# Graph network of four layers: the gates of a node's own rows computed by two row halves of TensorE, with their biases laid into PSUM by ScalarE

## The diff under test

The four products of 66 rows and 450 columns per block become four of 64 rows and 384 columns. Their weights `hT` and their columns lie alternately in partitions 0 to 63 and 64 to 127, and consecutive products write different PSUM banks. The bias rows are gone: ScalarE copies a row of 450 biases into the four banks before the products, which accumulate on it. Each bank is written by one bf16 product of TensorE first (`open_banks`, once). The four turns are plain float32 products with the identity matrix, to the two halves of PSUM's partitions in turn, so that the copy to `hT` is 128 x 256 instead of 64 x 512. The gates' columns are reordered, the weights take 1896 columns instead of 1512, and a second row of biases (450 columns) is loaded and added once in pass 0.

```diff
-NODE = 4 * D + 2
-GATES = NODE + G3
+N_RZ, N_HN, E_HN, E_RZ, E_IN, SCORE = 0, 2 * D, 3 * D, 4 * D, 6 * D, 7 * D
+HID = 6 * D
+GATES = SCORE + 2
...
-           ("dN", P, 32), ("haug", D + 2, GATES), ("wg", D, 2 * D), ("a2", D, 2), ("wn", D, G3))
+           ("dN", P, 32), ("whid", P, HID), ("gbias", P, GATES), ("wg", D, 2 * D), ("a2", D, 2), ("wn", D, G3))
...
-        hT = sb("hT", [D + 2, BLK])
+        hT = sb("hT", [P, IT // 2, P])
...
+        bias_more = T1[:].rearrange("p t g -> p (t g)")[:, 0:GATES]
...
                     sp.dma_start(W[:], weights).then_inc(w_loaded, 16)
+                    sp.dma_start(bias_more, biases).then_inc(w_loaded, 16)
...
             def weight_products():
-                pe.wait_ge(w_loaded, 16)
+                pe.wait_ge(w_loaded, 32)
...
+            def open_banks(lo, hi):
+
+                for bank in range(lo, hi):
+                    ins = pe.matmul(PS[:, bank, 0:GATES], tally[:, 1, 0:P], tally[:, 1, 0:GATES], start=True, stop=True)
+                ins.then_inc(banks_opened, 1)
+
             def turn_h3(b, bank):
                 for it in range(IT):
-                    ins = pe.transpose(PS[0:D, bank, it * P:(it + 1) * P], H3[:, b * IT + it, :], ident[:])
+                    half = slice(D * (it % 2), D * (it % 2) + D)
+                    ins = pe.matmul(PS[half, bank, it // 2 * P:(it // 2 + 1) * P], H3[:, b * IT + it, :], ident[:],
+                                    start=True, stop=True)
                 ins.then_inc(hT_made, 1)
 
             def hidden_gates(b):
+                pe.wait_ge(bias_put, b + 1)
                 pe.wait_ge(hT_saved, b + 1)
-                if b > 0:
-                    pe.wait_ge(pn_ready, b)
                 for it in range(IT):
-                    pe.matmul(G4[:, it, 0:GATES], hT[:, it * P:(it + 1) * P], haug_sb, start=True, stop=False,
+                    half = slice(D * (it % 2), D * (it % 2) + D)
+                    pe.matmul(G4[:, it, 0:HID], hT[half, it // 2, :], whid_sb[half, :], start=False, stop=False,
                               skip_group_check=True)
 
             def gates_above(b):
                 pe.wait_ge(acc_saved, 2 * NB + 2 * b + 2)
                 for it in range(IT):
-                    ins = pe.matmul(G4[:, it, D:D + EV], saved[:, 1, it * P:(it + 1) * P], we1_sb,
+                    ins = pe.matmul(G4[:, it, E_RZ:E_RZ + EV], saved[:, 1, it * P:(it + 1) * P], we1_sb,
...
                             pe.wait_ge(rows_ready, 2 * NB)
+                            open_banks(4, 8)
                         turn_h3(b, 0)
...
+            def put_bias(v, G, n):
+                if v > 0:
+                    act.wait_ge(pn_ready, v)
+                else:
+                    act.wait_ge(banks_opened, 1)
+                nc.scalar.copy(G[:, :, 0:GATES], gbias_sb.rearrange("p (o g) -> p o g", o=1).to_broadcast([P, n, GATES]))\
+                    .then_inc(bias_put, 1)
+
             def save_hT(b, bank):
                 act.wait_ge(hT_made, b + 1)
-                if b > 0:
-                    act.wait_ge(pn_ready, b)
-                nc.scalar.copy(hT[0:D, :], PS[0:D, bank, :]).then_inc(hT_saved, 1)
+                nc.scalar.copy(hT[:], PS[:, bank, 0:IT // 2 * P].rearrange("p (k n) -> p k n", n=P)).then_inc(hT_saved, 1)
 
             def a1(v, G, n):
                 act.wait_ge(v_ready, v + 1)
                 nc.scalar.activation(E[:, 0:n, :], V[:, 0:n, :], ACT.Exp)
-                nc.scalar.activation(TH[:, 0, 0:n, :], G[:, :, D:3 * D], ACT.Tanh, scale=0.5).then_inc(e_ready, 1)
+                nc.scalar.activation(TH[:, 0, 0:n, :], G[:, :, E_RZ:E_RZ + 2 * D], ACT.Tanh, scale=0.5).then_inc(e_ready, 1)
...
                         a4(b - 1, IT)
+                    put_bias(b, G4, IT)
                     save_hT(b, 0)
...
             act.drain()
+            act.wait_ge(prod_taken, 1)
             either_way(act, lambda below: pass2_below() if below else pass2())
...
                 dve.wait_ge(prod_made, 1)
+                dve.tensor_tensor(gbias_sb, gbias_sb, bias_more, ALU.add)
...
-            dve.memset(hT[:], 1.0)
...
+    w_e, w_n = a["L3_gnn_w_hh_e"].T, a["L3_gnn_w_hh_n"].T
+    whid = np.concatenate([w_n, w_e[:, 2 * D:], w_e[:, :2 * D]], axis=1)
+    bias = np.zeros((2, GATES), f32)
+    for lo, rows_, cell in ((N_RZ, slice(0, 2 * D), "n"), (E_RZ, slice(0, 2 * D), "e")):
+        bias[0, lo:lo + 2 * D] = a[f"L3_gnn_b_ih_{cell}"][rows_]
+        bias[1, lo:lo + 2 * D] = a[f"L3_gnn_b_hh_{cell}"][rows_]
+    for lo, name in ((N_HN, "b_hh_n"), (E_HN, "b_hh_e"), (E_IN, "b_ih_e")):
+        bias[0, lo:lo + D] = a[f"L3_gnn_{name}"][2 * D:]
...
-        "dN": np.diagonal(a["adj"]).reshape(RT, P).T, "haug": haug,
+        "dN": np.diagonal(a["adj"]).reshape(RT, P).T, "whid": twice(whid), "gbias": rows(bias[0]),
...
+        "biases": rows(bias[1]),
```

More of the change, by code:

```diff
@@ L75, in ring_plan, with gnn_stack @@
     return uses, loads
-def gnn_stack(nc, x, at, weights, out):
+def gnn_stack(nc, x, at, weights, biases, out):
     NB, UN = at.shape[0], at.shape[1]
@@ L134, in gnn_stack @@
         W = sb("W", [P, wwidth])
-        bd1_sb, w2s_sb, we1_sb, we2_sb, b2_sb, b_in_sb, dN, haug_sb, wg_sb, a2_sb, wn_sb = (
+        bd1_sb, w2s_sb, we1_sb, we2_sb, b2_sb, b_in_sb, dN, whid_sb, gbias_sb, wg_sb, a2_sb, wn_sb = (
             W[0:parts, lo:hi] for parts, lo, hi in wcols.values())
@@ L185, in gnn_stack @@
         diag_cleared = sem("diag_cleared")
+        banks_opened = sem("banks_opened")
+        bias_put = sem("bias_put")
         hT_made = sem("hT_made")
@@ L436, in tail3 @@
                 cols = slice(it * P, (it + 1) * P)
-                pe.wait_ge(pn_ready, v)
+                half = slice(D * (it % 2), D * (it % 2) + D)
+                pe.wait_ge(bias_put, v + 1)
                 G = G1[:, 0, :]
-                pe.matmul(G[:, 0:GATES], hT[:, cols], haug_sb, start=True, stop=False, skip_group_check=True)
-                pe.matmul(G[:, D:D + EV], saved[:, 1, cols], we1_sb, start=False, stop=False, skip_group_check=True)
-                pe.matmul(G[:, D:D + EV], saved[:, 2, cols], we2_sb, start=False, stop=True, skip_group_check=True)
+                pe.matmul(G[:, 0:HID], hT[half, it // 2, :], whid_sb[half, :], start=False, stop=False, skip_group_check=True)
+                pe.matmul(G[:, E_RZ:E_RZ + EV], saved[:, 1, cols], we1_sb, start=False, stop=False, skip_group_check=True)
+                pe.matmul(G[:, E_RZ:E_RZ + EV], saved[:, 2, cols], we2_sb, start=False, stop=True, skip_group_check=True)
                 pe.matmul(U1[:, G3:2 * G3], saved[:, 3, cols], v2_sb[:], start=True, stop=True)
@@ L448, in pass2_below @@
                 pe.wait_ge(rows_ready, 2 * NB)
+                open_banks(6, 7)
                 for k in range(PER):
@@ L557, in pass2_below @@
                         nc.scalar.copy(saved[:, k, :], PS[:, bank, :]).then_inc(acc_saved, 1)
-                    act.wait_ge(hT_made, b + 1)
-                    nc.scalar.copy(hT[0:D, :], PS[0:D, REST, :]).then_inc(hT_saved, 1)
+                    save_hT(b, REST)
                     for it in range(IT):
                         v = b * IT + it
+                        put_bias(v, G1, 1)
                         a1(v, G1, 1)
@@ L729, in d1 @@
                 dve.wait_ge(tail_ready, 2 * NB + v + 1)
-                ev = G[:, :, 4 * D:4 * D + 2]
+                ev = G[:, :, SCORE:SCORE + 2]
                 dve.tensor_scalar(V[:, 0:n, 0:2], ev, ALPHA, None, ALU.mult)
@@ L757, in d3 @@
                     dve.drain()
-                dve.tensor_tensor(T1[:, 0:n, 0:2 * D], T1[:, 0:n, 0:2 * D], G[:, :, NODE + D:NODE + 3 * D], ALU.add).then_inc(g_ready, 1)
+                dve.tensor_tensor(T1[:, 0:n, 0:2 * D], T1[:, 0:n, 0:2 * D], G[:, :, N_RZ:N_RZ + 2 * D], ALU.add).then_inc(g_ready, 1)
                 dve.tensor_tensor(T1[:, 0:n, 2 * D:G3], T1[:, 0:n, 2 * D:G3],
@@ L763, in d4 @@
                 dve.wait_ge(r_ready, v + 1)
-                for k, hn in ((0, G[:, :, 0:D]), (1, G[:, :, NODE:NODE + D])):
+                for k, hn in ((0, G[:, :, E_HN:E_HN + D]), (1, G[:, :, N_HN:N_HN + D])):
                     dve.scalar_tensor_tensor(RH[:, k, 0:n, :], TH[:, k, 0:n, 0:D], 1.0, hn, ALU.add, ALU.mult)
@@ L767, in d4 @@
                 dve.scalar_tensor_tensor(PN[:, 1, 0:n, :], RH[:, 1, 0:n, :], 0.5, T1[:, 0:n, 2 * D:G3], ALU.mult, ALU.add)
-                dve.scalar_tensor_tensor(PN[:, 0, 0:n, :], RH[:, 0, 0:n, :], 0.5, G[:, :, 3 * D:4 * D], ALU.mult, ALU.add)\
+                dve.scalar_tensor_tensor(PN[:, 0, 0:n, :], RH[:, 0, 0:n, :], 0.5, G[:, :, E_IN:E_IN + D], ALU.mult, ALU.add)\
                     .then_inc(pn_ready, 1)
@@ L908 @@
     bd1[D:, D:] = a["L1_gnn_weight"]
-    haug = np.zeros((D + 2, GATES), f32)
-    for base, k, cols in ((0, "e", "rzn"), (NODE, "n", "rz")):
-        whh, bih, bhh = a[f"L3_gnn_w_hh_{k}"], a[f"L3_gnn_b_ih_{k}"], a[f"L3_gnn_b_hh_{k}"]
-        haug[:D, base:base + D] = whh[2 * D:].T
```

(8 more changed lines are left out.)

## What the kernel has to compute

```python
h = relu(layernorm(x)); x = x + (1 - 0.1*h - 0.01*sum(h * (adj @ h), axis=1))
h = relu(layernorm(x)); x = x + (adj @ h) @ W1
h = relu(layernorm(x)); x = x + adj @ (h @ W2) + b2
h = relu(layernorm(x)); x = x + L3(h, adj)

def L3(h, adj):                      # A = adj without its diagonal d
    support = concat([(A > 0) @ h, (A < 0) @ h], axis=1)
    edge = gru_cell(support, h, w_ih_e, w_hh_e, b_ih_e, b_hh_e)
    # gat(): scores from (A > 0) @ hw and (A < 0) @ hw, softmax per row, times A, times hw = h @ W_gat
    node = gru_cell(gat(h, A, A, W_gat, a_gat), h, w_ih_n, w_hh_n, b_ih_n, b_hh_n)
    return d[:, None] * edge + d[:, None] * node

def gru_cell(x, h, w_ih, w_hh, b_ih, b_hh):
    ir, iz, inn = split(x @ w_ih.T + b_ih);  hr, hz, hn = split(h @ w_hh.T + b_hh)
    r = sigmoid(ir + hr);  z = sigmoid(iz + hz);  n = tanh(inn + r * hn)
    return (1 - z) * n + z * h
```

## The kernel as it stood

| | us |
|---|---|
| time, median of 3 runs (650.52 to 650.77) | 650.7 |
| the profiled execution: its own time | 650.37 |
| the profiled execution: span of the core | 648.2 |
| PE busy | 590.8 (91%) |
| DVE busy | 394.7 (61%) |
| ACT busy | 188.6 (29%) |
| line 375, gates of own rows, busy | 26.3 |

### Profiler output for the unedited kernel

How to read it: one execution, slowest core, us unless ns; L and a number is a source line. 1 busy time by engine, 2 the same in 40 slices (tenths; PEclk the granted TensorE clock), 3 DMA queues, 4 the chain that set the end, 5 groups by cost and what they waited for, 6 DMA issues and landing times.

```text
span 648.2 us, 6126 instructions
## 1 busy us (share of the span) xinstructions
PE 590.8 (91%) x2182; PEld 266.0 (41%) x2182; DVE 394.7 (61%) x696; ACT 188.6 (29%) x261; POOL 19.7 (3%) x46
## 2 busy tenths in 40 slices
PE   2768999999999999999887977999999999999991
PEld 0323444444444444333222322454545455454540
DVE  6889999793021979348894212638465664846544
ACT  1019757548483754000000000012122120212212
POOL 0000000000000000000000000000100110011000
PEclk9798999999999999999999999999999999999996
DMA  8927797789787600699999994588696888876000
GB/s 333 433 123 276 294 396 305 285 314 345 296 306 293 229 30 0 246 431 427 428 411 372 432 429 199 215 303 293 255 373 253 297 314 313 292 262 252 1 9 8
DMA packets 13379, 179.48 MB, mean 277 GB/s; under 512 B 1568, under 2 KB 1568, under 8 KB 2720
## 3 DMA queue, kind: packets, MB, share of 16 engines
q1 hardware_dynamic: 12960, 177.99, 70.3%
q0 software_dynamic: 384, 1.05, 0.4%
HBM read 177.98 MB, written 1.05 MB: 276 GB/s over the span
## 4 chain that ended last, share of the span: by engine, by line
PE 72%; DVE 13%; DMA 8%; ACT 4%; issue 1%; DVEq 1%; ACTq 0%; SPq 0%; POOL 0%
PE PS L328 29%; PE PS L406 18%; PE PS L426 9%; DMA ring<-in_at 7%; PE PS L351 6%; DVE tally L639 5%; PE PS L375 4%; ACT PS L498 2%; PE PS L381 2%; PE PS L289 2%; PE PS L387 1%; DVE st L604 1%; DVE work L602 1%; DVE work L600 1%; DVE st L596 1%
## 5 line engine op out<-in xcount | busy, mean ns | idle before, releaser
L328 PE MATMUL PS<-ring,H_buf 128*128 128x512 f32 x512 | 229.7, 609 | 22.2 <-DVE H_buf L610 22.2
L328 PEld LDWEIGHTS PS<-ring,H_buf 128*128 128x128 f32 x512 | 98.8, 195 | 146.7 <-issue 146.7
L351 PE MATMUL PS<-ring,H_buf 128*64 128x512 f32 x512 | 117.1, 604 | 17.3 <-DMA ring<-in_at 17.3
L639 DVE SCALAR_TENSOR_TENSOR tally<-ring,tally 128x2048 bf16<-128x2048 f32 x56 | 128.4, 2292 | 4.6
L498 ACT ACTIVATE PS<-ring 128x2048 f32<-128x2048 f32 x64 | 120.4, 1882 | 5.2
L406 PE MATMUL PS<-ring,H_buf 128*64 128x512 f32 x512 | 117.1, 599 | 1.1 <-issue 1.1
L726 DVE TENSOR_SCALAR pos<-ring 128x1024 fp32r<-128x1024 f32 x128 | 81.4, 691 | 43.5 <-PE PS L426 37.3
L351 PEld LDWEIGHTS PS<-ring,H_buf 128*64 128x64 f32 x512 | 34.9, 138 | 91.3 <-issue 59.8
L426 PE MATMUL PS<-pos,H3HL 128*128 128x512 f32 x256 | 69.4, 413 | 0.0
L406 PEld LDWEIGHTS PS<-ring,H_buf 128*64 128x64 f32 x512 | 33.9, 136 | 67.3 <-issue 67.2
L426 PEld LDWEIGHTS PS<-pos,H3HL 128*128 128x128 f32 x256 | 46.7, 188 | 18.5 <-issue 9.5
(11 more groups left out here) (91 smaller groups left out, 295.1 us busy)
## 6 DMA issues: line engine op xcount, KB each, us to landing
ring<-in_at SPq DMA_DIRECT2D x83, 2048.0 KB, 9.6
ring<-in_at SPq DMA_DIRECT2D x4, 512.0 KB, 7.6
out<-X POOLq DMA_DIRECT2D x8, 128.0 KB, 4.8
X<-in_x SPq DMA_DIRECT2D x1, 768.0 KB, 6.2
W<-in_weights SPq DMA_DIRECT2D x1, 756.0 KB, 14.3
X<-in_x SPq DMA_DIRECT2D x1, 256.0 KB, 3.0
```

The source lines that it names most:

```text
L328: ins = pe.matmul(PS[:, 4 + b % 2, :], H01[:, c, :], ring[:, slot, k, :], start=c == 0, stop=c == RT - 1)
L351: ins = pe.matmul(PS[half, 4 + i % 2, :], H2[:, c, :], ring[:, slot, q, :], start=j == 0 and q < 2, stop=j == UN - 1 and q >= UC - 2)
L639: ins = dve.scalar_tensor_tensor(tally4[:], A, 0.0, tally4[:], ALU.is_gt, ALU.add)
```

## Measured

Change in run time: -1.7%.

| | before | after |
|---|---|---|
| time, median of 4 runs, us | 650.74 (650.52 to 651.57) | 640.71 (640.35 to 642.33) |
| the profiled execution: its own time, us | 650.37 | 640.35 |
| the profiled execution: span, us | 648.2 | 638.2 |
| mean granted TensorE clock | 0.979 | 0.983 |

The account below looks back on a forecast made before the run. TensorE's chain of waits was taken to bound pass 2. From 650.7 us, gates -11.8, turns +0.8 and opening banks +0.75 gave 640.5; 641.0 was forecast, allowing for ring loads, range 638.0 to 647.0, faster 0.92.

Parts of the forecast that it names:

- gates, with the extra of the products behind them: Pass 2 gate products in two row halves: 1.75 us a block instead of 3.22, 11.8 less in eight blocks.
- turns, with the extra behind: Pass 2, turns as plain products in halves: 0.65 us for 0.56, 0.1 more a block, 0.8 in eight.
- opening the banks: First writing of the four PSUM banks by TensorE: costs about 0.75 us, once.
- copying the biases: Pass 2: ScalarE's copy, about 1.65 us, fits its 1.86 us wait before the copy of the turns; free.
- loading more weights and biases: The larger weights load while VectorE's norms set the time; free.
- waits for a ring load: A faster TensorE may meet a ring load now and then; forecast 641.0 us instead of the summed 640.5.
- TensorE sets the end in pass 2: Pass 2's chain of waits is TensorE's, ScalarE and VectorE wait for it; TensorE time saved there comes off the total.
- the rate of the column halves: Line 406's 16 records of 512 columns in 3.58 us, 0.224 each; expected of row halves too, gates 1.34 us.
- Fewer columns: Gates of 384 instead of 450 columns, one after the other: 2.75 us a block instead of 3.22.
- its 0.4: Gates, per block: 0.4 us more for filling the halves and for the change to whole-array products behind them.
- The way to a slower kernel that was named: Pass 2: row halves one after another (2.75 us), shape changes 0.3 each, turns 0.89; +0.46 a block, about 655; slower 0.04.

## Afterwards

### Why the prediction was right, and which of its steps were off

The time was forecast at 641.0 us, from 650.7, and is 640.71. The main cause is the one that was named: the gate products run side by side in the two halves of the array's rows. The same products with the same 384 columns took 2.77 us a block when all lay in one half and take 1.49 in two; that is 1.28 x 8 = 10.2 us, as much as the whole gain of 10.0. With the halves given up and the turns left as transposes the kernel took 651.3 us beside 651.7 of the kernel before on that chip, a ratio of 1.0000 (0.9985 to 1.0014): fewer columns, no bias rows and biases by ScalarE gave by themselves nothing that the times could tell from zero.

Step by step, a block (us):

| step | forecast | measured |
|---|---|---|
| gates, with the extra of the products behind them | 3.22 to 1.75 | 3.22 to 1.49 + 0.21 = 1.70 |
| turns, with the extra behind | 0.56 to 0.65 | 0.56 to 0.44 + 0.22 = 0.66 |
| opening the banks, once | 0.75 | 0.87 |
| copying the biases | free | free |
| loading more weights and biases | free | a wait of VectorE 0.43 longer, once; its cause is open |
| start of pass 2, with that wait | no change | 0.45 later |
| waits for a ring load | 0.5 in all | none |

The terms sum to 640.5, and 0.5 was put on top for ring loads that a faster TensorE might have to wait for. No such wait came. The 0.45 us by which pass 2 started later, which was in no term, filled its place; that the forecast is within 0.3 us of the time is in this part luck.

- **TensorE sets the end in pass 2.** Right. The stretch from the start of pass 2 to the last supports went from 227.2 to 216.9 us, and the chain of waits in it stays TensorE's. The ring's loads kept up: no product of the steady part waited for one.
- **Gates.** The size was right. I had taken the rate of the column halves (0.224 us a record of 512 columns) for the row halves and added 0.4 for their edges. The edges are 0.15 inside the piece (1.49 for the 1.34 of that rate) and 0.21 in the next. But my picture of how two halves fill was wrong, which cost the prediction nothing and one expectation 6 us: I thought that a product could not start before those ahead of it in the program, whatever half they used, so that an order with two products of the lower half first would take 2.3 us. It took 1.50, and two records were under way at once from the start. Since one half alone runs one record at a time, the upper half took its first product while the lower half still had two ahead of it in the program. (The records do not name the half; this is inferred from the two runs.) The Trainium skill, page "TensorE: Matmul & The Clock Gate", section "The mechanism", says that products start and end strictly in the order of the program; for products of two different halves the run with the changed order differs in the start, and the measurement decides.
- **Fewer columns.** In one half the gates go from 3.22 to 2.77, 0.45 a block, as the columns' share of 384/450 gives. But half of it is lost again: the whole-array products behind a 64-row product take 2.04 to 2.07 us, behind one of 66 rows 1.83. It is the same extra behind one half as behind two, so it goes with the return from a 64-row tile to the whole array. In each of the eight blocks the next weight load started with the last 66-row record, but 0.41 us after the last 64-row record. The prediction had this price inside its 0.4. The Trainium skill, page "TensorEngine Tiling (Array Packing)", section "Key Properties", says that a change of tiling mode drains TensorE; the late weight load and the 0.21 to 0.24 us agree with that.
- **Turns.** The sum was right (0.1 more a block, forecast and measured), its parts were not. As plain products in two halves they are quicker than the transposes (0.44 for 0.56), and the loss lies behind them: 2.07 for 1.85. The transposes, although 64 columns wide as well, have no such extra behind them: the next weight load starts with the last of them, and 0.20 us after the last plain record. Only the halves make plain turns bearable; in one half they took 0.87.
- **Biases.** The copy was right, the loading in part. ScalarE's copy takes 1.65 us, as estimated from its 2048-element pass of 1.88, and lies in a wait of ScalarE. Made twice, it left the time at 641.3 us and all pieces of TensorE as they were. The prediction also put the larger load of weights and biases at nothing, because VectorE's norms set the time there. But VectorE stood 0.47 us in front of its first norm step on the second load of `x`, before the change 0.05. It did so in all five kernels that have the change, between 17.8 and 18.1 us, so the wait very likely goes with the change; whether the loads make it is not shown.
- **Opening the banks and the start.** The four bf16 products took 0.87 us and not 0.75. The 0.45 us by which pass 2 starts later was not forecast. 0.30 of it stood at the first products behind the counting, at 64.6 us; this is VectorE's wait, less 0.15 by which the first load of `x` came earlier. (In the four other kernels with the change these products start at 64.7 to 64.8 us, before the change at 64.3.) Another 0.25 arose in front of the branch, and 0.10 were won between. The part at the branch cannot be put down to the change: that piece was 0.89 to 1.40 us in the five kernels that have the change, and 1.15 in the kernel before.

The way to a slower kernel that was named (halves one after the other, changes of shape and dearer turns on top: 0.46 us more a block, about 655 us) came near to what was measured with everything in one half: 656.0 us. A block cost 0.30 more there (-0.45 and +0.24 for the gates, +0.31 and +0.20 for the turns), 2.4 in eight; the opening took 0.87, and pass 2 started 1.6 us later than before the change. That is 4.9 of the 5.2 us between the two spans. The 1.6 was in no term, so the agreement with 655 is partly chance.

### What to carry to other kernels

Here going from 66 to 64 rows on a path that TensorE sets paid only once independent products filled both row halves; with one half empty the gain was 0.21 us a block, 1.7 in all before the opening. Count 0.2 us for each return to whole-array products, which with one half empty ate half of what the fewer columns saved. Consecutive gate products wrote different PSUM banks in every run; gates of two halves in one bank were not tried. If ones rows for a bias are what pushes the depth over 64, an idle ScalarE can lay the bias into PSUM first; here that took TensorE no time, as the copy ended before the products began. When a shape changes, read the piece behind it as well as the piece itself: for the gates and for the turns the loss stood in the next piece.

### What the runs showed of the hardware that was not expected

- Two halves of the array were not held to the program's order between them. With the order lower, lower, upper, upper, two records started within 0.03 us of each other, and the piece took 1.50 us for 1.49 of the alternating order.
- Whole-array products behind a 64-row tile took 0.21 to 0.24 us more than behind a 66-row product, whether one half or both had been in use. The first weight load behind the last 64-row record started 0.41 us after it, behind the last 66-row record at once.
- Plain float32 products that turn four 128 x 64 tiles took 0.87 us in one half of PSUM's partitions and 0.44 in two, transposes 0.56; behind the plain ones the whole-array products took 2.05 to 2.07 us, behind the transposes 1.85.
- The granted clock stood at 0.72 for the 6 us from 64 to 70 us in the executions of the two kernels with everything in one half (that is, at the lower of its two levels, 1.2 GHz, for part of them) and at 1.00 in the other four. From the first products behind the counting, at 64.7 us, to the branch in front of pass 2 they took 1.5 and 1.8 us more than the kernel after. Why the clock fell in these two is open.
